# Second layernorm of a fused attention and FFN kernel, taken in pairs of token tiles

## The diff under test

emit_p4b becomes emit_p4b_pair: both loads are issued first, then DVE takes the statistics of both tiles into separate columns of s_lncol; one square root on ACT and one reciprocal on DVE serve both. Then each tile is normalized, transposed and copied into s_lnfm, now by ACT; the buffer s_ytok stays single. In the tail, the parts of neighbouring tiles are interleaved (pa1, pa2, pa3 of a tile, pa1 of the next, pa4 of the first, ...), with a pair after every four parts for four times, and tile 9 alone at the end. In the FFN, tile 11 moves from behind the r phase to before it (with tile 10), tile 15 likewise (with tile 14); pairs (12, 13) and (16, 17) stay in front of the kv phases, behind the mix.

```diff
-    s_lncol = sbuf("s_lncol", [128, 12], F32)
+    s_lncol = sbuf("s_lncol", [128, 24], F32)
...
+    def emit_p4b_pair(b0, b1=None):
+        bs = [b for b in (b0, b1) if b is not None and b not in p4b_done]
+        if not bs:
+            return
+        dx2v = {}
+        for b in bs:
+            p4b_done.add(b)
+            wvx = {"ds": spill_cnt[b], "sv": ln2_done.get(b - 2, 0), "ss": p2_ss}
+            P.emit("gpsimd", (lambda b=b: (lambda e: e.dma_start(
+                out=s_x2[b % 2][:, :], in_=d_x2.ap()[128 * (b - 1):128 * (b - 1) + 128, :])))(),
+                waits=wvx, inc="dx2", amt=16)
+            dx2v[b] = P.now("dx2")
+        for b in bs:
+            L = 12 * (b % 2)
+            xti = s_x2[b % 2]
+            P.emit("vector", (lambda xti=xti, L=L: (lambda e: e.reduce_sum(
+                s_lncol[:, L:L + 1], xti[:, :], axis=AXX)))(),
+                waits={"dx2": dx2v[b]}, inc="sv")
...
+        Lmin = 12 * min(b % 2 for b in bs)
+        nb = len(bs)
+        sq_in = AP(s_lncol[:, :].tensor, Lmin + 5, [[24, 128], [12, nb]])
+        sq_out = AP(s_lncol[:, :].tensor, Lmin + 6, [[24, 128], [12, nb]])
+        rc_out = AP(s_lncol[:, :].tensor, Lmin + 7, [[24, 128], [12, nb]])
+        P.emit("scalar", (lambda sq_in=sq_in, sq_out=sq_out: (lambda e: e.activation(
+            out=sq_out, in_=sq_in, func=AF.Sqrt, bias=s_cst[:, 0:1])))(),
+            waits={"sv": P.now("sv")}, inc="ss")
+        P.emit("vector", (lambda sq_out=sq_out, rc_out=rc_out: (lambda e: e.reciprocal(rc_out, sq_out)))(),
+               waits={"ss": P.now("ss")}, inc="sv")
+        for b in bs:
+            L = 12 * (b % 2)
+            P.emit("vector", (lambda b=b, L=L: (lambda e: e.tensor_scalar(
+                out=s_ytok2[b % 2][:, :], in0=s_x2[b % 2][:, :],
...
+                waits={"st": ytok_used.get(b - 1, 0)}, inc="sv")
+            ln2_done[b] = P.now("sv")
+            wt = {"sv": ln2_done[b], "ss": max(p3_ss, yfm_evac.get(b - 1, 0))}
+            for cb in range(8):
+                P.emit("tensor", (lambda cb=cb, b=b: (lambda e: e.transpose(
...
+            ytok_used[b] = P.now("st")
+            ydst = AP(s_lnfm[:, :].tensor, 128 * b, [[NTB * 1024, 128], [2304, 8], [1, 128]])
+            P.emit("scalar", (lambda ydst=ydst: (lambda e: e.activation(
+                out=ydst, in_=PSB[6][:, 0:1024], func=AF.Copy)))(),
+                waits={"st": P.now("st")}, inc="ss")
+            yfm_evac[b] = P.now("ss")
...
-    for i, b in enumerate(tailb):
-        emit_p4a(b)
-        emit_p4b(i + 1)
-        if i >= 3:
-            emit_p4b(i + 3)
-    emit_p4b(8)
-    emit_p4b(9)
+    order = sorted(((ti + (0, 0.5, 0.9, 1.4)[i], ti, i) for ti in range(len(tailb)) for i in range(4)))
+    pairs = [(1, 2), (3, 4), (5, 6), (7, 8), (9, None)]
+    oi = 0
+    for k in range(5):
+        n = 4 if k < 4 else len(order) - oi
+        for _ in range(n):
+            _, ti, i = order[oi]
+            oi += 1
+            PAPARTS[i](tailb[ti])
+        emit_p4b_pair(*pairs[k])
...
-        wv = {"sv": yfm_evac[b_hi], "ld": ld_wvT,
+        wv = {"ss": yfm_evac[b_hi], "ld": ld_wvT,
...
-    p4b_grp((6, 7, 8, 9))
     emit_mix(0)
     emit_kph(0)
-    p4b_grp((10,)); emit_rph(0)
-    p4b_grp((11,)); emit_mix(1)
-    p4b_grp((12, 13))
+    emit_p4b_pair(10, 11)
+    emit_rph(0)
+    emit_mix(1)
+    emit_p4b_pair(12, 13)
     emit_kvph(0)
     emit_kph(1)
-    p4b_grp((14,)); emit_rph(1)
-    p4b_grp((15,)); emit_mix(2)
-    p4b_grp((16, 17))
+    emit_p4b_pair(14, 15)
+    emit_rph(1)
+    emit_mix(2)
+    emit_p4b_pair(16, 17)
     emit_kvph(1)
```

More of the change, by code:

```diff
@@ L736, in build_nc @@
     p4b_done = set()
[L738 to L758, removed]
@@ L760, in build_nc @@
-    tailb = [b for b in range(1, NTB) if b not in p4a_done_set]
-    for i, b in enumerate(tailb):
-        emit_p4a(b)
-        emit_p4b(i + 1)
-        if i >= 3:
-            emit_p4b(i + 3)
-    emit_p4b(8)
-    emit_p4b(9)
+    def emit_p4b_pair(b0, b1=None):
[16 more added lines that the diff above has]
+                waits={"dx2": dx2v[b]}, inc="sv")
+            for h in range(2):
+                P.emit("vector", (lambda xti=xti, h=h: (lambda e: e.tensor_mul(
+                    PS[7][:, 0:512], xti[:, h * 512:h * 512 + 512], xti[:, h * 512:h * 512 + 512])))(),
+                    inc="sv")
+                P.emit("vector", (lambda L=L, h=h: (lambda e: e.reduce_sum(
+                    s_lncol[:, L + 8 + h:L + 9 + h], PS[7][:, 0:512], axis=AXX)))(), inc="sv")
+            P.emit("vector", (lambda L=L: (lambda e: e.scalar_tensor_tensor(
+                out=s_lncol[:, L + 1:L + 2], in0=s_lncol[:, L + 8:L + 9], scalar=1.0,
+                in1=s_lncol[:, L + 9:L + 10], op0=ALU.mult, op1=ALU.add)))(), inc="sv")
+            P.emit("vector", (lambda L=L: (lambda e: e.tensor_scalar(
+                out=s_lncol[:, L + 2:L + 3], in0=s_lncol[:, L:L + 1],
+                scalar1=C1, scalar2=None, op0=ALU.mult)))(), inc="sv")
+            P.emit("vector", (lambda L=L: (lambda e: e.tensor_scalar(
+                out=s_lncol[:, L + 3:L + 4], in0=s_lncol[:, L + 1:L + 2],
+                scalar1=C1, scalar2=None, op0=ALU.mult)))(), inc="sv")
+            P.emit("vector", (lambda L=L: (lambda e: e.tensor_mul(
+                s_lncol[:, L + 4:L + 5], s_lncol[:, L + 2:L + 3], s_lncol[:, L + 2:L + 3])))(), inc="sv")
+            P.emit("vector", (lambda L=L: (lambda e: e.tensor_sub(
+                s_lncol[:, L + 5:L + 6], s_lncol[:, L + 3:L + 4], s_lncol[:, L + 4:L + 5])))(), inc="sv")
+        Lmin = 12 * min(b % 2 for b in bs)
[12 more added lines that the diff above has]
+                out=s_ytok2[b % 2][:, :], in0=s_x2[b % 2][:, :],
+                scalar1=s_lncol[:, L + 2:L + 3], scalar2=s_lncol[:, L + 7:L + 8],
+                op0=ALU.subtract, op1=ALU.mult)))(),
+                waits={"st": ytok_used.get(b - 1, 0)}, inc="sv")
[3 more added lines that the diff above has]
+                P.emit("tensor", (lambda cb=cb, b=b: (lambda e: e.transpose(
+                    PSB[6][:, cb * 128:cb * 128 + 128], s_ytok2[b % 2][:, cb * 128:cb * 128 + 128],
+                    s_ident[:, :])))(),
+                    waits=wt if cb == 0 else None, inc="st")
+            ytok_used[b] = P.now("st")
[4 more added lines that the diff above has]
+            yfm_evac[b] = P.now("ss")
```

## The computation

```python
def _layernorm(x, axis=-1, eps=1e-5):
    m = jnp.mean(x, axis=axis, keepdims=True)
    v = jnp.var(x, axis=axis, keepdims=True)
    return (x - m) / jnp.sqrt(v + eps)

# attention: logits per (token, window position), from windows of disp
weights = jax.nn.softmax(logits, axis=-1)
out = jnp.einsum('bntd,bntde->bnte', weights, val_win) ... @ W_cproj

# ffn
x_prev = jnp.concatenate([zeros(B, 1, C), x[:, :-1, :]], axis=1)
xr = mu_r * x + (1.0 - mu_r) * x_prev
xk = mu_k * x + (1.0 - mu_k) * x_prev
r = jax.nn.sigmoid(xr @ W_r)
k_act = jnp.square(jax.nn.relu(xk @ W_k))
out = r * (k_act @ W_v)

x = x + attention(_layernorm(x))
x = x + ffn(_layernorm(x))
```

## The kernel as it stood

| what | value |
|---|---|
| time, median of 3 (lowest to highest) | 3343.41 us (3342.44 to 3343.52) |
| profiled execution: time, span of its slowest core | 3343.15 us, 3341.5 us |
| spans of the 8 cores | 3331.7 to 3341.5 us |
| mean granted TensorE clock of the cores | 0.580 to 0.585 |
| PE, ACT, DVE busy | 51%, 32%, 25% of the span |
| chain that ended last: PE, ACT, issue, DVE, DMA | 40%, 23%, 19%, 11%, 6% |

### Profiler output for the unedited kernel

How to read it: one execution, slowest core, us unless ns; L and a number is a source line. 1 busy time by engine, 2 the same in 40 slices (tenths; PEclk the granted TensorE clock), 3 DMA queues, 4 the chain that set the end, 5 groups by cost and what they waited for, 6 DMA issues and landing times.

```text
span 3341.5 us, 21892 instructions; the slowest of 8 cores (3331.7 to 3341.5 us)
## 1 busy us (share of the span) xinstructions
PE 1691.4 (51%) x4568; PEld 468.9 (14%) x4568; DVE 843.5 (25%) x2499; ACT 1084.4 (32%) x1491; POOL 17.3 (1%) x32
## 2 busy tenths in 40 slices
PE   0065545445544545255555454545453364737776
PEld 0011111111111111011111121121111010101111
DVE  0002323333234233522122311111113413132001
ACT  0014655366663566344454133331100010101010
POOL 0000000000000000000000000000000000000000
PEclk9998565565565566565565555555555555555555
DMA  8400000010001000211010111111111001001001
GB/s 130 99 23 13 16 10 10 4 28 10 10 10 22 10 10 4 35 38 38 26 35 26 29 35 35 32 35 45 47 35 44 20 13 57 13 19 44 25 25 44
DMA packets 134678, 100.43 MB, mean 30 GB/s; under 512 B 111120, under 2 KB 112288, under 8 KB 134560
## 3 DMA queue, kind: packets, MB, share of 16 engines
q1 hardware_dynamic: 125152, 78.88, 9.0%
q0 software_dynamic: 9408, 20.15, 3.1%
HBM read 74.86 MB, written 35.40 MB: 33 GB/s over the span
## 4 chain that ended last, share of the span: by engine, by line
PE 40%; ACT 23%; issue 19%; DVE 11%; DMA 6%; DVEq 1%; ACTq 0%; SPq 0%; POOLq 0%
ACT s_actT L443 10%; ACT s_actT L433 7%; PE ps L695 5%; PE ps L878 5%; PE ps L824 5%; PE ps L850 5%; PE ps L283 4%; DMA Ebuf<-s_zero 4%; PE ps L456 3%; PE ps L619 2%; PE ps L615 2%; DVE s_eh L497 2%; PE ps L304 2%; PE ps L644 2%; PE ps L638 2%
## 5 line engine op out<-in xcount | busy, mean ns | idle before, releaser
L456 PE MATMUL ps<-s_actT,s_bd 128*32 128x512 bf16 (+1 forms) x1280 | 459.6, 507 | 625.2 <-ACT s_actT L443 451.9
L443 ACT ACTIVATE s_actT<-s_argT,s_pcols 128x512 bf16<-128x512 bf16 (+1 forms) x640 | 368.4, 646 | 43.3 <-DVE s_argT L422 31.0
L422 DVE TENSOR_TENSOR s_argT<-s_dD 128x512 bf16<-128x512 bf16 (+1 forms) x640 | 203.3, 379 | 396.8 <-ACT s_actT L433 234.3
L433 ACT ACTIVATE s_actT<-s_argT,s_bdmgc 128x2048 bf16<-128x2048 bf16 x128 | 256.3, 2002 | 61.7 <-DVE s_argT L422 50.5
L422 DVE TENSOR_TENSOR s_argT<-s_dS 128x512 bf16<-128x512 bf16 (+1 forms) x640 | 203.2, 379 | 223.5 <-ACT s_actT L443 159.2
L456 PEld LDWEIGHTS ps<-s_actT,s_bd 128*32 128x32 bf16 x1280 | 125.6, 119 | 934.4 <-issue 920.0
L878 PE MATMUL ps<-s_wval,s_kact 128*128 128x512 bf16 x256 | 149.5, 584 | 60.3 <-DVE s_x2r L887 23.9
L695 PE MATMUL ps<-s_wcp,s_atok 128*128 128x512 bf16 x272 | 152.2, 560 | 54.6 <-ACT s_atok L668 15.7
L824 PE MATMUL ps<-s_xk,s_wkT 128*128 128x512 bf16 x256 | 149.5, 584 | 58.0 <-DVE s_xk L810 19.9
L283 PE MATMUL ps<-s_wval,s_lnfm 128*128 128x512 bf16 x272 | 145.6, 535 | 49.0 <-ACT s_lnfm L272 9.3
L850 PE MATMUL ps<-s_wrT,s_xr 128*128 128x512 bf16 x256 | 149.5, 584 | 38.2
(11 more groups left out here) (104 smaller groups left out, 1278.4 us busy)
## 6 DMA issues: line engine op xcount, KB each, us to landing
s_wbt<-Ebuf SPq DMA_DIRECT2D x68, 191.0 KB, 3.5
Ebuf<-s_zero SPq DMA_DIRECT2D x16, 544.0 KB
X2buf<-s_xrel SPq DMA_DIRECT2D x17, 512.0 KB, 2.6
s_x<-X2buf POOLq DMA_DIRECT2D x17, 512.0 KB, 4.0
s_xt<-xs SPq DMA_DIRECT2D x33, 256.0 KB, 4.1
s_xrel<-xs SPq DMA_DIRECT2D x33, 256.0 KB, 4.1
s_x2r<-X2buf SPq DMA_DIRECT2D x16, 512.0 KB, 3.7
out<-s_x2r SPq DMA_DIRECT2D x16, 512.0 KB, 2.6
```

The source lines that it names most:

```text
L422: (lambda e: e.tensor_sub(s_arg[slot][:, 0:W], srcT[:, srcOff + c0 - 63 + j: srcOff + c0 - 63 + j + W], srcT[:, srcOff + c0: srcOff + c0 + ...
L433: P.emit("scalar", (lambda half=half: (lambda e: e.activation(out=s_actT[:, 2048 * half:2048 * half + 2048], in_=s_argT[:, 2048 * half:204 ...
L443: P.emit("scalar", (lambda slot=slot, W=W, bias=bias: (lambda e: e.activation(out=s_act[slot][:, 0:W], in_=s_arg[slot][:, 0:W], func=AF.Ge ...
L456: (lambda e: e.matmul(PS[bank][32 * q:32 * q + 32, 0:W], s_bd32[:, pi * 128 + v * 32: pi * 128 + v * 32 + 32], s_act[slot][:, 0:W], start= ...
```

## Timing with the edit

The edit saved 3.5% of the run time.

The kernel after takes 3227.47 us (median of 8 runs, 3226.75 to 3228.64) against 3343.38 us: a ratio of 0.9653, 95% interval 0.9643 to 0.9664, or 115.9 us less. The profiled execution's spans are 3220.7 to 3226.7 us on the 8 cores, at a mean granted clock of 0.583 to 0.587.

What follows compares the result with a forecast made beforehand. No engine was taken to be at its peak where the change acts: PE stands still while a tile's layernorm passes between engines. Savings of 55 us (tail) and 66 us (FFN), about 121 us off 3343.38, gave 3222 us, range 3203 to 3243.

Steps and rivals of the forecast that it cites:

- The tail, forecast 55 us: Tail: nine tiles' layernorm holding PE falls from about 110 us to about 57; with smaller waits, about 55 us won.
- near 11 us a pair: Tail: exposed per pair remain the square root, then twice a normalizing pass and transposes, about 4.5 us a tile.
- a few us of other waits of PE: Tail: interleaving hides a few us of evacuation waits, while pa4's add becomes exposed instead.
- The FFN, forecast 66 us: FFN: mix and statistics fall under the r phase, so 33 us are won, twice, 66 us.
- left before the r phase and 12 behind it: FFN: PE's remaining exposed wait, about 11 us before the r phase and 12 behind it, instead of 55.5.
- The granted clock stayed at 0.50: Both stretches: the granted clock of 0.50 stays, since PE still waits for each instruction.
- The way to a slower kernel: Tail and FFN: DVE reaches statistics only when PE already waits, giving all back, near 3350 us; slower had chance 0.02.
- the sum: Whole kernel: the wins of tail and FFN, 55 and 66 us, all on the path, about 121 us.

## Review

### Why the prediction was right

The forecast was 3222 us, in a range of 3203 to 3243; the time is 3227.5. The main cause of the measured outcome is order: DVE's statistics and mix, which stood between PE's phases, now run under them. With the tail's old order put back alone the kernel took 3274.8 us and the tail was 47.0 us longer; with the FFN's put back alone it took 3280.3 us and each of the two stretches was 27.2 us longer. Together that is 101.4 of the 118.4 us by which these stretches had shrunk.

- **The tail, forecast 55 us, is 53.0 us shorter** (352.9 to 299.9 us). The time for which a pair's layernorm still holds PE was forecast as "near 11 us a pair", about 57 us with the lone tile 9; it measures 12.0 us for the first pair, with a load of ACT's table in it, 10.8 to 10.9 for the other three and 11.7 for the lone tile, 56.2 us in all. Interleaving was to hide a few us of other waits of PE, about 2 us more than pa4's add brings. This was right in sign, but smaller: PE's waits before the layernorm's transposes fell by 52.3 us, which leaves 0.7 of the 53.0 for everything else.
- **The FFN, forecast 66 us, is 65.4 us shorter**: 149.4 to 116.7 us from the first k to the first kv phase, twice. About 11 us were forecast to be left before the r phase and 12 behind it; they are 11.1 and 11.7.
- **The granted clock stayed at 0.50 in both stretches**, as forecast; that is the lower of the two levels, 1.2 GHz, and a transpose of the layernorm takes 264 ns before and after. No part of the win is a faster PE. The reason given for it, that PE waits for each instruction, was not tested by a run.
- **The way to a slower kernel did not come about.** The prediction said that it would end near 3350 us if DVE reached the statistics only when PE already waits. In the second pair of the tail DVE was done with both tiles 8.1 us before it could use the root. Only with the tail's old order did the statistics stand behind pa4's add; the first pair then held PE for 23.5 us instead of 12.0.
- **Missing from the sum** is the difference between the stretches, 118.4 us, and the time, 115.9. In the traces the tail begins at 2287.7 us on the slowest core before and at 2291.0 after, and nothing in front of it was changed but the width of one small buffer. The cores of one kernel differ there by up to 10 us, so this could be spread. But the means of the eight cores fall into two groups: 2283.3 us in the kernel before and 2285.1 in its variant with another order in the FFN, 2287.5 to 2289.5 in the new kernel and its three variants. A small loss in front of the tail is thus not excluded, and its cause is open.

What the prediction did not take apart is what order and pairs are worth each. In the FFN, the kernel before with only the order changed (single tiles, each with its own root, copies on DVE) took 3308.5 us and saved 18.3 us a stretch. There the second tile's statistics stand in DVE's queue behind the first tile's copy, which waits for PE. With pairs, whose statistics come ahead of both copies, but still a root for each tile and copies on DVE, a stretch was 12.7 us shorter again; sharing the root and the reciprocal and moving the copies to ACT brought the last 1.7 of the 32.7. In the tail these hand-overs brought 4.3 us, so 7.7 us of stretch time over the whole kernel (3236.1 us without them). How the rest of the tail's win is shared between interleaving and pairs is not shown.

The Trainium skill, page "Perfetto Trace Analysis", section "Optimization Strategy", says that a kernel whose limiting engine changes over time may gain from interleaving its regimes. The trace agrees: where one tile's layernorm held up PE in the tail before, DVE was busy for 6.46 of 12.8 us and PE for 1.94, and with the tail's old order in place of the interleaved one the tail took 47.0 us longer at the same busy times of DVE and ACT.

### What to carry to other kernels

Where every engine works in the order of emission, a short instruction on one engine can hold back long work on another: a square root of 0.3 us, queued behind a phase's sigmoids on ACT, kept DVE idle for 42.8 us with a mix of 18 us ready behind it. Before counting what a batched instruction saves, look for what stands behind it in the queues, and emit work whose inputs are ready ahead of anything that waits for PE. Then count what stays exposed step by step from the trace's own rows: here such a sum, root, normalizing pass, transposes, came within 1 us of the measured exposure (about 57 us against 56.2 in the tail, 23 against 22.8 in a stretch of the FFN).

### What the runs showed of the hardware

The stretches repeat far better than the spans. On each of the eight cores the tail took 352.9 to 353.1 us before and 299.8 to 299.9 after, though their spans differed by up to 9.8 us before; most of that is there when the tail begins. Over the cores of one kernel the tail differs by 0.8 us at most, in the kernel before with another order in the FFN. A change of 4 us can so be read from one trace by its stretch, but not from the span.

The switch of ACT's table cost little more than the load itself. In the kernel after, behind the r phase, the sigmoid, the load and the root follow each other in the timeline of ACT:

```profile
2695.91 0.60 ACT L904 ACTIVATE s_rtok<-ps 128x512 bf16<-128x512 f32 x1 [5.27 <-PE ps L899]
2696.58 1.28 ACT L780 ACT_TABLE_LOAD   x1
2697.88 0.30 ACT L780 ACTIVATE s_lncol<-s_lncol,s_cst 128x2 f32<-128x2 f32 x1
```

From the sigmoid's end to the root's start it is 1.37 us. The Trainium skill, page "ScalarE: Activation LUTs", section "What ACT_TABLE_LOAD costs", gives the load as about 1283 ns and a drain of about 1380 ns with it, 2.66 us in all. The load agrees; a drain of that size does not show in the 1.37 us here, and the measurement decides.
